# The one-hot matrices of a graph-attention score stage: two ScalarE activations in place of one VectorE comparison

**Trace summary.** How to read it: one execution, slowest core, us unless ns; L and a number is a source line. 1 busy time by engine, 2 the same in 40 slices (tenths; PEclk the granted TensorE clock), 3 DMA queues, 4 the chain that set the end, 5 groups by cost and what they waited for, 6 DMA issues and landing times. The chain is left out here.

```text
span 2986.0 us, 52389 instructions
## 1 busy us (share of the span) xinstructions
PE 2342.4 (78%) x12594; PEld 1568.4 (53%) x12708; DVE 2250.7 (75%) x10890; ACT 1007.8 (34%) x2354; POOL 862.4 (29%) x906
## 2 busy tenths in 40 slices
PE   3676597489999999278867899999964888397868
PEld 1444486245555555156663455555532766275656
DVE  5666666889999999954478899999997444745434
ACT  1777696150100000123365100000011335364434
POOL 0000000017777776100000677777730000000101
PEclk8999799699999999599988999999987999697979
DMA  1000600249999999065532899999943554240121
GB/s 27 1 2 3 289 14 6 67 143 340 339 339 330 330 329 321 0 156 162 156 73 97 272 343 335 326 334 329 332 140 77 164 162 111 69 214 27 35 70 29
DMA packets 403361, 514.58 MB, mean 172 GB/s; under 512 B 31435, under 2 KB 337350, under 8 KB 401542
## 3 DMA queue, kind: packets, MB, share of 16 engines
q1 hardware_dynamic: 335266, 235.04, 27.1%
q0 software_dynamic: 66560, 274.39, 25.4%
q10 hardware_dynamic: 1252, 1.80, 0.2%
HBM read 412.46 MB, written 98.65 MB: 171 GB/s over the span
## 5 line engine op out<-in xcount | busy, mean ns | idle before, releaser
L961 POOL DMA_INDIRECT rows<-row_table,idx x832 | 793.4, 954 | 579.8 <-POOLq L140 302.3
L1012 PE MATMUL z_ps<-xr,hot_ta 128*128 x2400 | 660.5, 382 | 50.0 <-DVE rows L1055 19.4
L1023 PE MATMUL z_ps<-rows,ident 128*128 128x256 f32 x1664 | 567.9, 423 | 7.7 <-DMA rows<-row_table,idx 6.5
L1055 DVE SCALAR_TENSOR_TENSOR rows<-rows,att_all 128x128 f32<-128x128 f32 x1664 | 417.2, 287 | 3.5
L1012 PEld LDWEIGHTS z_ps<-xr,hot_ta 128*128 128x128 bf16 x2496 | 241.2, 97 | 326.0 <-issue 211.2
L1055 DVE SCALAR_TENSOR_TENSOR rows<-z_ps,att_all 128x128 f32<-128x128 f32 x1664 | 406.9, 280 | 0.0
L1398 PE MATMUL acc_m<-xr,hot_m 128*128 x1984 | 341.4, 293 | 76.6 <-issue 52.7
L1398 PEld LDWEIGHTS acc_m<-xr,hot_m 128*128 128x128 f32 x1984 | 282.8, 195 | 141.7 <-issue 136.6
L1081 DVE TENSOR_TENSOR rows<-z_ps,rows 128x256 f32<-128x256 f32 x832 | 346.9, 417 | 8.3 <-PE z_ps L1023 8.3
L1023 PEld LDWEIGHTS z_ps<-rows,ident 128*128 128x128 f32 x1664 | 252.6, 192 | 109.6 <-DMA rows<-row_table,idx 14.8
L2249 PE MATMUL dense_ps<-cnt,h_part 128*128 128x512 f32 (+1 forms) x525 | 218.3, 416 | 106.3 <-ACT cnt L2230 93.5
(11 more groups left out here) (442 smaller groups left out, 3652.0 us busy)
## 6 DMA issues: line engine op xcount, KB each, us to landing
xr<-kept_rows SPq DMA_DIRECT2D x124, 512.0 KB, 4.1
kept_rows<-rows SPq DMA_DIRECT2D x416, 128.0 KB, 5.4
spread_a<-rel_rows SPq DMA_DIRECT2D x208, 128.0 KB, 5.3
counts_line<-counts SPq DMA_DIRECT2D x1, 19550.0 KB
counts<-counts_line SPq DMA_DIRECT2D x6, 3200.0 KB, 18.1
rows<-row_table,idx POOLq DMA_INDIRECT x832, 5.7
row_table<-xl_ring SPq DMA_DIRECT2D x50, 258.0 KB, 2.0
rows<-row_table SPq DMA_DIRECT2D x32, 320.0 KB, 7.6
```

The source lines that it names most:

```text
L961: nc.gpsimd.indirect_dma_start(out=rows[:, u, :], out_offset=None, in_=table, in_offset=bass.IndirectOffsetOnAxis(ap=c.idx[:, n:n + 1], ax ...
L1012: nc.tensor.matmul(ps[:, n % Z, :], hot, tile[:, m, 0:HC], start=m == 0, stop=False, skip_group_check=True)
L1023: nc.tensor.matmul(ps[:, n % Z, HALF_C:HC], c.ident[:, :], rows[:, n % ROWS, HALF_C:HC], start=False, stop=True, skip_group_check=True).th ...
L1055: return nc.vector.scalar_tensor_tensor(out=rows[:, n % ROWS, h * C:(h + 1) * C], in0=z, scalar=0.0, in1=g.att[:, h * C:(h + 1) * C], op0= ...
```

**Starting point.**

| | us |
|---|---|
| median of 3 runs | 2992.27 |
| lowest and highest run | 2991.39, 2993.29 |
| the profiled execution, its own time | 2988.12 |
| its span, from first to last instruction | 2986.0 |
| busy in the span: PE, DVE | 2342.4, 2250.7 |
| busy in the span: ACT, POOL | 1007.8, 862.4 |

**Computes.**

```
xl = (x @ Wl + bl).reshape(n, H, C)                     # H = 4 heads, C = 128 channels
xr = (x @ Wr + br).reshape(n, H, C)
s  = leaky_relu(xl[src] + xr[dst], 0.2)                 # one row of H*C values per edge
e  = einsum('ehc,hc->eh', s, att)                       # four scores per edge
ex = exp(e - segment_max(e, dst)[dst])
alpha = ex / segment_sum(ex, dst)[dst]
out = segment_sum(alpha[:, :, None] * xl[src], dst).mean(axis=1) + b
x = relu(layer_norm(out + x))
```

**Patch.** DVE's `one_hot` is removed. ACT makes the same matrix in two activations: the absolute value of `spread` minus the partition's number (with the bias `below`, which holds minus the partition's number), written over `spread`, and then the relu of one minus that, which is one where the difference is zero and zero elsewhere, since the numbers are whole. Between the two ACT waits for its own first one (`apart`). ACT makes the first two matrices ahead of its loop and matrix k+2 right after the `lin` copy of the slots 4k+2 and 4k+3; DVE fills `below` once, ahead of its loop. The waits for the load and for `z` move with the function.

```diff
+        below = ctx.enter_context(nc.sbuf_tensor(fresh(nc, "below"), [P, 1], F32))
...
             @block.scalar
             def _(act):
+                def one_hot(k):
+
+                    act.wait_ge(s["spread"][k % HOTS], 16 * (k // HOTS + 1))
+                    if k >= HOTS:
+                        act.wait_ge(s["z"], (k - HOTS + 1) * HALF)
+                    mine = spread[:, k % HOTS, :]
+                    nc.scalar.activation(mine, mine, ACT.Abs, bias=below[:, 0:1]).then_inc(s["apart"], 1)
+                    act.wait_ge(s["apart"], k + 1)
+                    nc.scalar.activation(hot_t[:, k % HOTS, :], mine, ACT.Relu, bias=1.0, scale=-1.0)\
+                      .then_inc(s["hot_t"], 1)
+
+                act.wait_ge(s["below"], 1)
+                for k in range(HOTS - 1):
+                    one_hot(k)
                 for k in range(GROUPS):
...
                         nc.scalar.copy(lin[:, k % 2, u:u + 2, :], rows[:, at:at + 2, HC:XLW]).then_inc(s["lin"], 1)
+                        if n % HALF == 2 and n // HALF + HOTS - 1 < HALVES:
+                            one_hot(n // HALF + HOTS - 1)
...
-                def one_hot(k):
-
-                    dve.wait_ge(s["spread"][k % HOTS], 16 * (k // HOTS + 1))
-                    if k >= HOTS:
-                        dve.wait_ge(s["z"], (k - HOTS + 1) * HALF)
-                    nc.vector.tensor_scalar(hot_t[:, k % HOTS, :], spread[:, k % HOTS, :], c.part[:, 0:1], None,
-                                            ALU.is_equal).then_inc(s["hot_t"], 1)
...
-                for k in range(HOTS - 1):
-                    one_hot(k)
+                nc.vector.tensor_scalar(below[:, :], c.part[:, 0:1], -1.0, None, ALU.mult).then_inc(s["below"], 1)
...
-                    if n % HALF == 2 and n // HALF + HOTS - 1 < HALVES:
-                        one_hot(n // HALF + HOTS - 1)
```

More of the change, by code:

```diff
@@ L945, in gat_scores @@
         rows = ctx.enter_context(nc.sbuf_tensor(fresh(nc, "rows"), [P, ROWS, ROW], F32))
-        with phase(nc, used=0, gathered=ROWS, spread=HOTS, hot_t=0, z=0, sides=0, side=0, lin=0, added=0, summed=0,
+        with phase(nc, used=0, gathered=ROWS, spread=HOTS, below=0, apart=0, hot_t=0, z=0, sides=0, side=0, lin=0, added=0, summed=0,
                    vec=0, kept=ROWS // 2) as (block, s):
```

**Outcome.**

| | before | changed |
|---|---|---|
| median, first comparison | 2992.17 | 2951.47 (4 runs, 2949.66 to 2952.97) |
| median, second comparison | 2992.1 | 2943.59 (5 runs, 2943.39 to 2948.75) |
| profiled execution: span | 2986.0 | 2950.0 |
| first score stage | 550.65 | 529.88 |
| second score stage | 551.51 | 529.72 |

A forecast was written before the change was run, and what follows sets the result against it. DVE was taken as the bound at 1.2975 us per slot, with POOL's gathers next at 1.250 to 1.258. Gains of 20.6 and 21.5 us in the two stages, together 42, taken from 2992.3 gave 2950 us, range 2940 to 2969.

The forecast's parts named there:

- The bound before: Score stages before the change: DVE bounds at 1.2975 us per slot, then POOL at 1.250 to 1.258, PE at 1.19.
- 0.26 us per comparison: DVE's one-hot: its cost from start to next start; 27 us per stage if DVE remained the bound, both 54.
- DVE's own end: DVE in a stage: some 6 us after the first gather, 512.7 of work, about 3 slow start, through at about 1176.
- The new end: End of each stage: POOL's gathers at 1.254 us set it; 20.6 and 21.5 us gained, together 42.
- The tail: Stage's end after the last gather's start: 5.7 us to landing, 2.5 left for DVE and PE, 1.2 lateness.
- The 1.2 us of lateness: Stage's end: gathers land up to 1.9 us after the median, DVE makes up only 0.02 per slot; 1.2 us taken.
- The start: Stage's start: first matmul about 1 us later, some 0.7 us lost, vanishing since DVE gets ahead of the gathers' pace.
- Transfers: Rival at the DMA engines: transfers limit gathers, at about 340 GB/s 2969 (0.12), or at present pace 2990 (0.05).
- GpSimd released: Rival at POOL: long gathers vanish with DVE's comparison, 1.250 us per gather, 1.7 less per stage, 2947 us; chance 0.17.
- ScalarE late: Rival on ACT: a pair over 3.3 us makes DVE wait for the side copy; 3075 us at 4.5; chance 0.03.
- DVE busy 98%, PE and DVE idle for the gather: Sign in the changed kernel's trace: DVE busy about 98%, PE and DVE idle before line 1023 for the gather.

The follow-up runs named there:

- the first experiment: Changed kernel with the old comparison put back on DVE, on spare buffers, while ACT still makes the matrices: 2991.88 us, ratio 1.0002.
- the 64 rows in the kernel before: Kernel before the change, with gathers fetching 64 rows and not 128 from slot 14 on: 2988.1 us, ratio 0.9986.
- the run with 64 rows: Changed kernel with gathers fetching 64 rows and not 128 from slot 14 on: 2937.7 us.
- the narrow gathers: Changed kernel with gathers of 516 in place of 644 floats per row, the number of gathers and rows kept: 2950.0 us.
- the lighter DVE: Changed kernel with the reduction of head 3 left out on DVE in one slot of four: 2945.0 us.
- more loads: Changed kernel with SP loading a second spare broadcast of 128 KB per half, which nobody reads: 2949.4 us.

**Why the prediction was right, step by step.**

- **The bound before.** DVE, with POOL at 1.250 to 1.258 and PE at 1.19 behind it: shown by the first experiment (DVE's cost back, gain gone) and by the 64 rows in the kernel before (POOL relieved, nothing gained). The price per slot was read from one group: 1.2975 us. From slot 200 to 408, where DVE alone sets the pace, it was 1.303, and 1.238 without comparisons in the run with 64 rows, where 1.2325 was taken. The difference of the two, which is what the forecast used, is the same, 0.065.
- **0.26 us per comparison, and not all of it comes back.** DVE's full relief would have been 27 us per stage. It gave 21 to 22. Less work per gather released 6 us more (523.6), which is DVE's own end as the prediction had it: some 6 us of start, 512.7, and 3 for the slow start make 522.
- **The new end.** The pace was taken as 1.254 and was 1.253 in one profile, 1.250 in the other, that is 0.4 to 1.7 us a stage. Why a gather takes 3 ns more in one execution than in another is open. The tail was 9.65 against 9.4. Gains were forecast at 20.6 and 21.5 and were 20.8 and 21.8.
- **The 1.2 us of lateness in it.** The size was right, the reason was not. The prediction had DVE catch up with the gathers (its own work through at about 1176 us, supply at 1184) and be late only behind a late landing. In the trace DVE never catches up. It starts a slot 8.0 to 8.5 us after the slot's gather was issued, from slot 50 to slot 410. Slots 50 and 400, gather and line 1089:

```profile
719.61 0.95 POOL L962 DMA_INDIRECT rows<-row_table,idx  x1 [0.30 <-issue]
1158.07 0.95 POOL L962 DMA_INDIRECT rows<-row_table,idx  x1 [0.30 <-DMA kept_rows<-rows]
```

```profile
727.81 0.42 DVE L1089 TENSOR_TENSOR rows<-z_ps,rows 128x256 f32<-128x256 f32 x1
1166.06 0.42 DVE L1089 TENSOR_TENSOR rows<-z_ps,rows 128x256 f32<-128x256 f32 x1
```

  That is 8.20 and 7.99 us. A landing and PE's part alone are 5.8 + 0.55. What holds DVE there is told in the last section. The starts also show who leads. Between DVE's last use of slot n-14 and gather n, which needs its buffer, there were never less than 7.8 us from slot 50 on. In the kernel before this reserve shrinks from 7.8 us at slot 50 to 0.35 at slot 200, and then it comes back to 0.35 again and again.
- **The start.** The first matmul came 3.76 us after the first gather, 1.07 later than before (660.41 against 656.65, with first gathers at 656.65 and 653.96), as forecast, and DVE's first slot 0.55 later. In the tail of 9.65 us nothing of it is to be seen. But it is not true that a late start vanishes of itself, as DVE makes up nothing on the way: with the narrow gathers DVE's first slot came 9.15 us after its gather, in place of 6.32, and from slot 50 to slot 410 it stayed 9.1 to 9.5 us behind.
- **Transfers** (given 0.12 and 0.05): out. They carry 369 GB/s at the same pace, so the doubt drawn from the DMA share had no ground (the prediction writes 1.01 for it, have 1.02). Its 434 KB per slot is too much: its own parts, 330 + 65 + 33, make 428. That is why 346 GB/s was forecast and 342 came.
- **GpSimd released** (given 0.17): in part this came true beside the forecast. The long gathers did go, from 45 in a stage to 1 to 3 with the first counted, and the pace was 1.250 or 1.253 in two executions. The forecast and this rival lie 3 us apart, less than the medians scatter, so the time cannot choose between them; both have the same bound and the same gain from DVE. The rule of the Trainium skill ("SBUF — State Buffer", "SBUF: two separate sides") of a two-port operation that locks out GpSimd is borne out by the trace of before from both sides, though no row names the mode of this comparison: 55 of 55 gathers took 0.05 to 0.10 us more when the comparison had started 0.10 to 0.20 us ahead of them, and the comparison took 0.47 in place of 0.34 us all 18 times it started 0.6 us into a gather. The prediction saw only the second of these, as its rows end at 860 us.
- **ScalarE late** (0.03): the mechanism exists, its point was mis-sized. It left out that DVE trails the newest gather by some 1.5 us more, which gives the side copy more time. The limit is not 3.3 us but between 3.9 and 5.3, and at 5.3 what binds is ACT's own work of 11.0 us per group.
- **DVE busy 98%, PE and DVE idle for the gather:** half of this sign appeared. PE waited 14.1 us for gathers in 450 us. DVE is busy 49.8 of 50 us as before, and waited 0.2 us in 450. Where its spare 0.02 us per slot went is in the last section.

**What to carry to other kernels.**

Before moving work off the busiest engine, take each other engine's distance from start to start in a stretch where nobody holds it up, for instance while it still fills its ring; the gain ends at the next of these paces, here after 43 of 54 us. The receiving engine needs only enough idle time and slack in its queue, even if the operation is five times as dear there (1.29 against 0.26 us). And where the rest of a program scatters by 7 us, compare the stage and not the total.

**What the hardware showed beside.**

**A gather's start stretches a two-input operation on DVE.** Where a gather starts 0.02 to 0.04 us after a DVE operation that reads two operands from SBUF, that operation takes some 0.07 us longer. In both stages of the changed kernel this holds for 109 of 110 heads and for 92 of 92 half sums; where the gather started up to 0.03 us before the operation it is 0.01 to 0.04 us, and from 0.05 us after it on nothing. Timeline of the changed kernel, DVE first, then POOL:

```profile
905.49 0.41 DVE L1089 TENSOR_TENSOR rows<-z_ps,rows 128x256 f32<-128x256 f32 x1
...
906.25 0.36 DVE L1064 SCALAR_TENSOR_TENSOR rows<-rows,att_all 128x128 f32<-128x128 f32 x1
...
906.75 0.41 DVE L1089 TENSOR_TENSOR rows<-z_ps,rows 128x256 f32<-128x256 f32 x1
...
907.50 0.26 DVE L1073 TENSOR_TENSOR half_sum<-side 128x32 f32<-128x32 f32 x1
```

```profile
906.28 0.95 POOL L962 DMA_INDIRECT rows<-row_table,idx  x1 [0.30 <-issue]
907.54 0.95 POOL L962 DMA_INDIRECT rows<-row_table,idx  x1 [0.30 <-issue]
```

The head at 906.25 takes 0.36 and not 0.28, the sum at 907.50 0.26 and not 0.18, and the slot from 905.49 to 906.75 is 1.26 us, not 1.18. From 900 to 1100 us 18 of 320 such heads took 0.07 us more, 14 took 0.01 to 0.02 more, and 19 of the 20 half sums took 0.07 more. That makes 2.8 us in 160 slots, 0.018 per slot: about what lies between the 1.2325 of a group without stretches and the gathers' 1.253. In the kernel before, in the same 200 us, 4 heads and 2 of 19 half sums were stretched. So DVE does not wait for the gathers by standing idle. The likely account, argued from these counts and from the constant 8.0 to 8.5 us behind the gathers, is that it runs up to their beat, is pushed back by a stretched operation, and stays in step. No operation with an operand in PSUM was stretched. This is what the same page of the Trainium skill says in its section "Who interferes with whom", that two inputs from SBUF contend with GpSimd's reads, and the trace agrees, at 0.07 us. That it does not set the pace is shown by the lighter DVE, which idles at the same stage length.

**The cost of a gather on POOL hardly depends on its size.** 1.25 us from start to start for 128 rows of 2576 bytes and for 128 rows of 2064 bytes, 1.21 for 64 rows of 2576.

**A DMA share of 1.0 is no limit.** In stretches of 50 us it stood at 1.00 with 334 GB/s (comparison put back) and at 1.04 with 373 GB/s (more loads); from 700 to 1150 us the gathers of these two landed in 5.6 and 5.9 us in the median. At 292 GB/s it was 0.96, and they landed in 5.1.
